# Attention value products in batches of four key tiles in every fourth unit, instead of two in every second unit

## The edit

In groups 1 to 6 the value products of the group before are issued for key tiles 0 to 3 after the third unit, and for tiles 4 to 7 after the seventh. Before, they were issued for two tiles each after the second, fourth, sixth and eighth unit. Group 7 keeps its own schedule. The matmuls, their number and their operands are the same.

```diff
 ADDS = T - 1
+VALUES = 4
...
-                if 1 <= g < LAST and r % 2 == 1:
-                    for t in range(r - 1, r + 1):
+                if 1 <= g < LAST and r % VALUES == VALUES - 2:
+                    first = r // VALUES * VALUES
+                    for t in range(first, first + VALUES):
                         outputs(g - 1, t)
```

## What the kernel has to compute

```python
q = (x @ Wq + bq).reshape(b, n, H, HD)
k = (x @ Wk + bk).reshape(b, n, H, HD)
v = (x @ Wv + bv).reshape(b, n, H, HD)
scores = jnp.einsum('bqhd,bkhd->bhqk', q, k) / jnp.sqrt(jnp.float32(HD))
scores = scores + (1.0 - adj)[None, None, :, :] * -1000000000.0
attn = jax.nn.softmax(scores, axis=-1)
out = jnp.einsum('bhqk,bkhd->bqhd', attn, v).reshape(b, n, d)
return out @ Wo + bo
```

## Where the time went without the edit

| what | value |
|---|---|
| time, median of 3 runs | 236.92 us (236.47 to 237.41) |
| the profiled execution: span of the slowest core | 235.3 us (cores 231.7 to 235.3) |
| TensorE (PE) busy | 218.5 us, 93% |
| VectorE (DVE) busy | 182.7 us, 78% |
| ScalarE (ACT) busy | 158.4 us, 67% |
| chain that ended last, by engine | PE 76%, DVE 9%, POOL 5%, ACT 3%, DMA 3% |
| granted TensorE clock, mean of the core | 0.999 |

### Profiler output for the unedited kernel

One profiled execution on the slowest core, in us unless ns is written; L12 is line 12 of the kernel. 1 busy time (PEld: TensorE's weight loads), 2 busy tenths in 40 slices (PEclk: granted clock), 3 DMA queues, 4 the chain that ended last, 5 costly groups with the idle time before them and its releaser, 6 DMA issues.

```text
span 235.3 us, 4728 instructions; the slowest of 8 cores (231.7 to 235.3 us)
## 1 busy us (share of the span) xinstructions
PE 218.5 (93%) x1774; PEld 170.2 (72%) x1774; DVE 182.7 (78%) x322; ACT 158.4 (67%) x277; POOL 74.5 (32%) x91
## 2 busy tenths in 40 slices
PE   3599999998799999799999999999999999999991
PEld 1399888986599898566777777676767677667680
DVE  0367996459973666999989899889898888986854
ACT  2446769035492132999998998989989968977610
POOL 8100497048441470005113031031220310470362
PEclk9999999999999999999999999999999999999999
DMA  6899970000004423783111011010110100000012
GB/s 134 248 299 313 309 128 1 4 0 0 0 14 100 102 59 92 165 198 79 28 29 43 0 42 28 10 45 20 28 39 4 50 20 0 0 33 17 0 47 89
DMA packets 14501, 16.55 MB, mean 70 GB/s; under 512 B 2960, under 2 KB 11152, under 8 KB 14480
## 3 DMA queue, kind: packets, MB, share of 16 engines
q1 hardware_dynamic: 14480, 16.26, 26.3%
HBM read 8.39 MB, written 1.05 MB: 40 GB/s over the span
## 4 chain that ended last, share of the span: by engine, by line
PE 76%; DVE 9%; POOL 5%; ACT 3%; DMA 3%; issue 2%; SPq 1%; POOLq 0%; DVEq 0%
PE PS L761 25%; PE PS L582 18%; PE PS L775 12%; PE PS L730 12%; POOL QO L478 5%; PE PS L680 4%; DMA xTin<-in_xT 3%; PE PS L795 2%; DVE rel L1074 2%; PE PS L602 1%; DVE rf L1082 1%; ACT nr L971 1%; DVE nr L1173 1%; PE PS L641 1%; DVE w L1061 1%
## 5 line engine op out<-in xcount | busy, mean ns | idle before, releaser
L1173 DVE CUSTOM_DVE_ANT_0 nr<-PS,negmask 128x1024 f32<-128x1024 f32 x64 | 77.7, 1218 | 2.4 <-issue 1.0
L971 ACT ACTIVATE nr<-nr,least 128x1024 f32<-128x1024 f32 x64 | 73.5, 1148 | 3.3 <-DVE least L1173 2.4
L761 PEld LDWEIGHTS PS<-ident,nr 128*128 128x128 f32 x512 | 56.2, 141 | 21.6 <-issue 14.5
L761 PE MATMUL PS<-ident,nr 128*128 128x128 f32 x512 | 69.3, 278 | 2.1 <-DVE qlo L1131 1.3
L1258 DVE COPY pt<-PS 128x512 f32<-128x512 f32 x56 | 38.6, 689 | 9.9 <-PE PS L761 9.5
L1003 ACT ACTIVATE pt<-PS 128x512 f32<-128x512 f32 x64 | 38.0, 593 | 11.2 <-PE PS L761 11.2
L730 PE MATMUL PS<-KS,QS 128*128 128x512 f32 x128 | 45.1, 433 | 0.0
L516 POOL TENSOR_TENSOR rrow<-rowsum,minus 128x8 f32<-128x8 f32 (+1 forms) x8 | 12.5, 1563 | 78.2 <-ACT nr L971 78.2
L775 PE MATMUL PS<-pt,vs 128*32 128x256 f32 x448 | 30.2, 385 | 0.0
L929 ACT ACTIVATE rel<-rf 128x512 fp32r<-128x512 f32 x16 | 10.1, 631 | 20.9 <-DVE rf L1082 20.9
L582 PE MATMUL PS<-v0h,rel 128*128 128x256 f32 x128 | 23.8, 284 | 0.0
(11 more groups left out here) (101 smaller groups left out, 260.9 us busy)
## 6 DMA issues: line engine op xcount, KB each, us to landing
negmask<-in_adj SPq DMA_DIRECT2D x4, 1024.0 KB, 13.1
KS<-k SPq DMA_DIRECT2D x16, 128.0 KB
KS<-k SPq DMA_DIRECT2D x24, 64.0 KB, 2.0
QS<-QO SPq DMA_DIRECT2D x48, 32.0 KB, 1.9
xTin<-in_xT SPq DMA_DIRECT2D x4, 256.0 KB, 7.1
xs<-in_x SPq DMA_DIRECT2D x1, 1024.0 KB, 14.1
QS<-qlo SPq DMA_DIRECT2D x24, 32.0 KB, 1.9
out<-x SPq DMA_DIRECT2D x3, 256.0 KB, 2.2
```

Source lines behind the costliest of these rows:

```text
L761: last = nc.tensor.transpose(PS[:, turn_bank((half, u)), i * P:(i + 1) * P], nr[:, u % NRING, t * P:(t + 1) * P], ident[:])
L971: act.activation(nr[:, u % NRING], nr[:, u % NRING], ACT.Exp, bias=least[:, u:u + 1], scale=-1.0, accum_out=rowsum[:, u:u + 1]).then_inc(p ...
L1173: v.tensor_tensor_reduce(out=nr[:, u % NRING], in0=PS[:, k:k + 2].rearrange("p k n -> p (k n)"), in1=negmask[:, q0 // P + qi], scale=1.0, ...
```

## Expected

The prediction took TensorE alone to set the pace in groups 1 to 6. Up to 3.6 us saved on batch switches, less 1.2 to 2.4 us of waits, left a gain of about 2 us: 234.8 us, range 232.9 to 237.2 us.

## On the chip

The kernel now needs 1.1% more time.

The changed kernel took 240.13 us (median of 4 runs, 239.95 to 240.47) against 237.16 us for the kernel before in the same comparison (236.47 to 237.58): ratio 1.0109, 95% interval 1.0076 to 1.0141. It is slower by some 2.6 us by that ratio (the medians differ by 2.97 us). The profiled execution took 239.95 us, with spans of 235.3 to 237.8 us.

The account below looks back on a forecast made before the run.

Parts of the forecast that it names:

- What bounds the kernel: Groups 1 to 6: TensorE alone sets the pace, one period of two units being 3.83 us.
- What is saved: Value products, groups 1 to 6: 12 entries and exits fewer at 0.30 us together, 3.6 us; 1.8 if only exits.
- What is lost: Behind the first long batch, ScalarE catching up makes TensorE wait 0.2 to 0.4 us in six groups, 1.2 to 2.4 us.
- The other side: ScalarE's lag stalls TensorE 1 us per group behind both batches, 6 us against 3.6: 239.3 us; slower by over 0.5%: 0.15.

## Afterwards

### Why the prediction was wrong

**The main cause of the slowdown.** With batches of value products every fourth unit TensorE gets four sets of transposes in a row with no batch among them, and runs through them faster than the path through VectorE and ScalarE delivers. A group of eight units took 15.96 us where TensorE's own work is 14.96 us: 1.00 us lost, against 0.58 us saved on the switches.

The larger part, some 0.65 us, is a latency. The scores are computed three units ahead. Between a unit's scores and its transposes TensorE then has only two other units' transposes and scores to do, 2 x (0.87 + 0.47) = 2.68 us, if no batch falls in between, while mask (1.22 us) and exponential (1.25 us) with the hand-overs took 2.74 us from the end of the scores (142.32) to the start of the transposes (145.06). What shows it is a run of the changed kernel in which ScalarE's extra work was moved out of the way, the second copy to the third unit and the row sums behind the seventh: a group still took 15.61 us, 0.33 us and 0.32 us too much in its two halves, and in both the chain of waits ran through the exponential with none of ScalarE's copies in it.

The smaller part, 0.35 us, is ScalarE's queue, with the second copy and the row sums in it: that much the two moves took off. During the long batch the engines could have worked ahead, but their next instructions wait for the transposes behind it: ScalarE sat idle 0.94 us and VectorE 1.17 us.

That the distance of the batches decides, and not their length alone, is shown by a pair of runs with three batches per group of 3, 3 and 2 tiles. With batches after the second, fifth and eighth unit, never over three units apart, the chain of waits there was TensorE's own work alone, and a group took 15.25 us, the kernel 236.61 us. With the middle one moved from the fifth to the sixth unit, four apart, a group took 16.14 us and the kernel 241.23 us; the stretch of four has the second copy and the row sums in it, and the chain ran through ScalarE's queue. Batches of four tiles were only run four units apart, so whether their length adds to the loss is open.

**What bounds the kernel: right in groups 1 to 5, not in group 6.** It was said that TensorE alone sets the pace in groups 1 to 6. With the copies of ScalarE and VectorE cut to a quarter in the kernel before, a group took the same 15.54 us. In group 6 of the kernel before the chain of waits already left TensorE for VectorE, from 188.24 to 190.49 us (L1173 mask, L1258 copy):

```profile
188.61 1.13 DVE nr L1173
...
189.83 0.61 DVE pt L1258
```

**What is saved: right in size.** Entering and leaving a batch was put at 0.15 us each, 12 times, 3.6 us. The trace after has 0.14 us for an entry (1.86 us for 32 matmuls against 2.00 us for 2 x 16) and 0.15 us for an exit, 0.58 us a group, which would be 3.5 us over six; only the groups before the sixth were measured so. The run with three evenly spaced batches bears it out: one entry and one exit fewer made a group 0.29 us shorter.

**What is lost: the step that failed.** The prediction put the waits at 0.2 to 0.4 us in each of six groups, 1.2 to 2.4 us in all, behind the first long batch only. Measured are 1.00 us a group, 0.68 us in the half that holds the first batch and 0.32 us in the other. Two things were wrong in it.

First, the second batch was taken to cost nothing. Its 0.32 us has no long gap in it: the exponential ends just as TensorE gets there, 0.05 us late, and the set of eight transposes then takes 1.14 us instead of 0.87 us. The timeline shows what differs, the start of the weight loads (PEld) against that of the matmuls (PE), first for a set of transposes (L762) whose data was there and then for the late one:

```profile
143.27 1.03 PEld L762 LDWEIGHTS PS<-ident,nr 128*128 128x128 f32 x8
143.50 1.04 PE L762 MATMUL PS<-ident,nr 128*128 128x128 f32 x8
...
145.06 0.90 PEld L762 LDWEIGHTS PS<-ident,nr 128*128 128x128 f32 x8 [0.49 <-ACT nr L973]
145.06 1.14 PE L762 MATMUL PS<-ident,nr 128*128 128x128 f32 x8
```

In the first the loads start 0.23 us ahead of the matmuls, behind the scores still running; in the second they start with them. The Trainium skill ("TensorE: Matmul & The Clock Gate", section "Step-by-step: what each phase is for") says that TensorE pulls a weight load ahead of matmuls still in flight; the first of these sets agrees. Being just in time is already 0.27 us late, and a sum that only asks "is the data there when TensorE comes" misses it. That the late loads are the whole of the 0.27 us is read from these rows; no run isolates it.

Second, the wait behind the first long batch was put down to ScalarE's second copy and the row sums. They account for the smaller part: moving the copy to the third unit took 0.27 us off a group, moving the row sums 0.06 us, both 0.35 us, of 1.00. Cutting the copies of both engines to a quarter took 0.32 us off. The rest is mask and exponential in sequence, which was not in the prediction's sum.

**The other side.** As the strongest way to a slower kernel the prediction named 1 us of waits in every group, behind both batches, 239.3 us. The size came out (1.00 us a group), but for the most part by a mechanism that it had not seen, so the agreement is in part luck. The time of 240.13 us lies a little over it. Four groups account for 1.84 us of the slowdown, and the stretch from group 5 into group 7, with the output projection of the earlier groups, for 1.03 us; in it the chain again runs through ScalarE's copies and exponentials, from 198.96 to 203.55 us, but how much of the 1.03 us that makes was not isolated.

### What to carry to other kernels

Where work is gathered into fewer, longer batches on the engine that sets the pace, the other engines lose the time in which they caught up: compare the latency of the side path (here scores to transposes, 2.74 us) with what the pacing engine has to do between two ends of it when no batch falls there (2.68 us), for the worst unit, not on average. Here, with a look-ahead of three units, each of the seven kernels with batches four units apart lost 0.65 to 1.00 us a group, whatever else was moved or lightened; three batches of 3, 3 and 2 tiles, at most three units apart, kept half of the saved switches and lost nothing in groups 1 to 5, and the whole kernel gained 0.25%.

### What the runs showed of the hardware that was not expected

- Eight fp32 128x128 transposes take 0.87 us behind scores, 1.02 us behind value products that use 32 columns each, and 1.14 to 1.16 us when their input comes just in time. The granted clock was 1.00 of full speed, which is the 2.4 GHz level, from 127 to 185 us in the kernels before and after.
- Instruction order inside ScalarE matters when it has run dry. Behind the batch that ends at 140.83 us its exponential started at 141.95, although the mask that it needed had ended by 140.72, because the copy of the transposes stands ahead of it and came at 141.46. The Trainium skill says of ScalarE that it is "strict FIFO" ("TensorE: Matmul & The Clock Gate", section "Architectural detail: the array is 16× 32×32, not 1× 128×128"); this trace agrees. Its rows (L1175 mask, L1005 and L1260 copies of the two engines, L973 exponential):

```profile
140.63 0.09 DVE L1175 DVE_READ_ACCUMULATOR2_ANT least<- 128x1 f32 x1
...
141.46 0.60 ACT L1005 ACTIVATE pt<-PS 128x512 f32<-128x512 f32 x1 [0.94 <-PE PS L762]
141.89 0.69 DVE L1260 COPY pt<-PS 128x512 f32<-128x512 f32 x1 [1.17 <-PE PS L762]
141.95 1.14 ACT L973 ACTIVATE nr<-nr,least 128x1024 f32<-128x1024 f32 x1
```

- TensorE counts as busy for 58.00 of 58 us in the kernel before and for 56.00 after, in the same stretch. The idle 2.00 us come to 0.55 us a group of 15.96 us, of the 1.00 us lost; the rest is inside what counts as busy, in sets of transposes that take longer.
